# A two-layer transformer block on eight cores: loads in another order, the MLP residual through TensorE, and two stage ends left out

### What does this kernel compute?

```python
def _ln(x, g, b): ...                       # layer norm, eps 1e-5
# layer 0 attention: x is (8, 2048, 1024) f32, 16 heads of 64
Q = _ln(x @ Wq + bq, gq, betaq)
K = [0; _ln(x @ Wk + bk, gk, betak)];  V = [0; _ln(x @ Wv + bv, gv, betav)]
phi_Q = tanh(Q @ Wfq + bfq) + 1;  phi_K = tanh(K @ Wfk + bfk) + 1
score = softmax(mean over rows of Qh / 8, against Kh)     # one probe per head
KV = einsum(phi_K * score, V);  Ksum = sum(phi_K * score)
a = _ln(phi_Q @ KV / (phi_Q @ Ksum + 1e-6), ga, ba)
out = a + (gelu(a @ W1 + b1) @ W2 + b2) + x               # W1 1024x4096
x = layernorm(x + out)
# layer 0 FFN: all operands to blockwise fp4 (blocks of 16) and back
x = layernorm(x + fp4(silu(fp4(x) @ fp4(w_gate).T) * (fp4(x) @ fp4(w_up).T)) @ fp4(w_down).T)
# layer 1 attention: causal softmax, 16 heads, weights attn_W (1024x3072)
x = layernorm(x + softmax_causal(q k / 8) v @ out_W + out_b)
# layer 1 mixing: shifted token mix, sigmoid(xr W_r) * (relu(xk W_k)^2 W_v)
x = layernorm(x + r * (k_act @ W_v.T))
```

### What was edited?

Wk is loaded once all of x has been transposed, and Wv later. W2's cast is cut into 32 pieces, three after each of the weight tiles 5 to 15. A weight tile's result now stays in one buffer for all tiles, so that it waits for the store of the tile before. Eleven weight tiles run beside Q, K and V, six beside the features of K, two before the attended rows, and 49 in the MLP. W1's load stands in GpSimd's program before the load of tile 18. The MLP's residual a goes into the PSUM sum by a product of the transposed a with the identity, and x is loaded again over the buffer of a, and added twice with the sum. The last down projection has the transposes of the FFN weights between its loads, the first two FFN inputs are rounded before its sums, and the stage ends around FFN, the transposes of x and layer 1's queries are gone: weights are loaded after the last gate product, and x is transposed by DMA instead of TensorE. Queries and keys go by blocks of rows, four banks instead of three. The buffers G1, G2 and G4 swap roles in layer 1.

```diff
-        ORDER = ("mlp", "ffn", "x2t", "qkv", "attn", "oproj", "mix")
+        ORDER = ("ffn", "qkv", "attn", "oproj", "mix")
...
-        WQ_AT = {("mlp", tc): range(8 + 15 * tc if tc else 13, 23 + 15 * tc) for tc in range(QC)}
+        WQ_AT = {("mlp", tc): range(16 + 13 * tc if tc else 19, 29 + 13 * tc) for tc in range(QC)}
         WST = [XST[:, :], ROT[:, :].bitcast(F32)]
+
+        def staging(k):
+
+            return 0 if k in (8, 9, 10) else k % 2
+
+        def staged_last(k):
+
+            return next((j for j in range(k - 1, -1, -1) if staging(j) == staging(k)), None)
...
-        XQT = [BIG[:, 67584 + i * 1024:68608 + i * 1024] for i in range(2)]
+        XQT = [KVN[:, :], BIG[:, 67584:68608]]
...
+                    if k2 == 0:
+                        for j in range(4):
+                            for ft in range(FT):
+                                tt = tc * 4 + j
+                                last = h.matmul(DB[j][ft // 4][:, ft % 4 * 128:ft % 4 * 128 + 128],
+                                                blk(G1, ft, T, tt * 128, tt * 128 + 128), ident[:, :],
+                                                start=False, stop=False)
...
-            ends("mlp")
-
-            begin(e, "ffn")
...
-                    if i >= 2:
-                        e.wait_ge(ac.at("ffn", "silu", i - 2))
+                    e.wait_ge(ac.at("ffn", "silu", i - 2) if i >= 2 else dv.at("mlp", "sum", 12 + (0, 1, 3)[i]))
...
-            ends("ffn")
-
-            begin(e, "x2t")
-            transposes("x2t", TT, lambda i, j: blk(G2, i, D, j * 128, j * 128 + 128), lambda i: None)
-            ends("x2t")
-            begin(e, "qkv")
-            e.wait_ge(w_ld.at("qkv"))
-            e.wait_ge(row_ld.at("qkv"))
+
+            e.wait_ge(l0_ld["awqk"].at("all"))
             for i in range(64):
-                qk, t, qc = i // 32, i // 4 % 8, i % 4
-                if i >= 3:
-                    e.wait_ge(dv.at("qkv", "qk", i - 3))
-                chain([PS[i % 3][:, :]],
-                      [blk(G3, 8 * qk + ft, 1024, t * 128, t * 128 + 128) for ft in range(FT)],
-                      [[blk(G1, ft, T, qc * CW, qc * CW + CW)] for ft in range(FT)]
+                qk, qc, t = i // 32, i // 8 % 4, i % 8
+                if i < 4:
+                    e.wait_ge(ac.at("ffn", "silu", 95))
+                    e.wait_ge(dv.at("ffn", "h", 95))
+                else:
+                    e.wait_ge(dv.at("qkv", "qk", i - 4))
+                e.wait_ge(x2_tr[qc].at("all"))
+                chain([PS[i % 4][:, :]],
+                      [blk(QKW, 8 * qk + ft, 1024, t * 128, t * 128 + 128) for ft in range(FT)],
+                      [[blk(G4, ft, T, qc * CW, qc * CW + CW)] for ft in range(FT)]
...
+                    if k:
+                        e.wait_ge(qw_st[(k - 1) % 2].at(k - 1))
                     h.tensor_tensor(q, x, mag, op=ALU.subtract).then_inc(*dv.inc("wx", k))
                     after()
-                    if k >= 2:
-                        e.wait_ge(qw_st[k % 2].at(k - 2))
-                    h.tensor_tensor(grp(dst), grp(q), spread(64), op=ALU.mult).then_inc(*dv.inc("wq", k))
...
-                    if n < 32 and n % 4 == 2:
+                    if n < 44 and n % 4 == 2:
...
-                if tt % 3 == 2:
-                    weight_tiles(range(8 + tt // 3, 9 + tt // 3))
+                if tt in (1, 4, 7, 9, 12, 14):
+                    weight_tiles(range(11 + tt * 6 // 15, 12 + tt * 6 // 15))
...
+            weight_tiles(range(17, 19))
...
-            for tt in range(TT):
-                a = blk(G2, tt, D)
-                e.wait_ge(a_tr[tt // 4].at("all"))
-                e.wait_ge(bc_ld.at("a"))
-                h.tensor_tensor(a, a, BCT[0][:, :], op=ALU.mult).then_inc(*dv.inc())
-                after()
-                h.tensor_tensor(a, a, BCT[1][:, :], op=ALU.add).then_inc(*dv.inc())
-                e.wait_ge(x_ld[tt % 2].at("at", tt))
-                after()
-                h.scalar_tensor_tensor(a, rot(tt % 2), 2.0, a, op0=ALU.mult, op1=ALU.add
-                                       ).then_inc(*dv.inc("at", "r", tt))
...
+                if tc == QC - 1:
+                    quant_input(0)
+                    quant_input(1)
...
+                    e.wait_ge(xr_ld[tc].at("all"))
                     for half in range(2):
                         r = blk(G2, tt, D, half * 512, half * 512 + 512)
-                        h.tensor_tensor(r, DB[j][half], r, op=ALU.add).then_inc(*dv.inc("mlp", "sum", tt))
+                        h.scalar_tensor_tensor(r, r, 2.0, DB[j][half], op0=ALU.mult, op1=ALU.add
+                                               ).then_inc(*dv.inc("mlp", "sum", tt))
...
-            normalize(QC - 1)
-            weight_tiles_stored(range(66, 68))
-            ends("mlp")
...
+                    if tt == 0 and j == 0:
+                        normalize(QC - 1)
...
-                if k >= 2:
-                    e.wait_ge(dv.at("wx", k - 2))
-                h.dma_start(out=WST[k % 2][:, 0:w], in_=src[t * 128:(t + 1) * 128, c:c + w]
-                            ).then_inc(*qw_ld[k % 2].inc(k))
+                if staged_last(k) is not None:
+                    e.wait_ge(dv.at("wx", staged_last(k)))
+                h.dma_start(out=WST[staging(k)][:, 0:w], in_=src[t * 128:(t + 1) * 128, c:c + w]
+                            ).then_inc(*qw_ld[staging(k)].inc(k))
 
             def weight_tile_out(k):
                 src, t, dst, dt, c, w = WQT[k]
                 e.wait_ge(dv.at("wq", k))
-                h.dma_start(out=dst[dt * 128:(dt + 1) * 128, c:c + w], in_=BCT[k % 2][:, 0:w]
+                h.dma_start(out=dst[dt * 128:(dt + 1) * 128, c:c + w], in_=QSC[:, 2048:2048 + w]
...
+            def w2_casts(i0, i1):
+                for i in range(i0, min(i1, 32)):
+                    h.dma_start(out=dram["w2scr"][i * 128:(i + 1) * 128, :],
+                                in_=dram["W2"][i * 128:(i + 1) * 128, :]).then_inc(*w2_cast.inc("all"))
+
+            def x_again(c):
+                for tt in range(c * 4, c * 4 + 4):
+                    e.wait_ge(a_tr[c].at("all"))
+                    h.dma_start(out=blk(G2, tt, D), in_=dram["x"][tt * 128:(tt + 1) * 128, :]
+                                ).then_inc(*xr_ld[c].inc("all"))
             l0_x(0)
-            l0_x(1)
             l0_weight("Wq", WAB)
             l0_row("bq", 0)
-            for i in range(2, TT):
+            for i in range(1, TT):
                 l0_x(i)
             l0_row("bk", 1)
+            weight_tile_in(0)
+            weight_tile_in(1)
+            e.wait_ge(x_tr[TT - 1].at("x"))
             l0_weight("Wk", G3[:, 0:8192])
-            l0_weight("Wv", G3[:, 8192:16384])
-            weight_tile_in(0)
-            for k in range(0, 8):
-                weight_tile_in(k + 1)
+            for k in range(68):
                 weight_tile_out(k)
-                if k == 3:
+                if k == 1:
+                    l0_weight("Wv", G3[:, 8192:16384])
+                    broadcast("v", ("gv", "betav"))
+                if k == 4:
                     e.wait_ge(mm.at("p", 15))
                     l0_weight("Wfk", WAB)
...
-                    for i in range(4):
-                        h.dma_start(out=dram["w2scr"][i * 1024:(i + 1) * 1024, :],
-                                    in_=dram["W2"][i * 1024:(i + 1) * 1024, :]).then_inc(*w2_cast.inc("all"))
...
+                if 5 <= k < 16:
+                    w2_casts(3 * k - 15, 3 * k - 12)
+                if k == 8:
+                    e.wait_ge(mm.at("p", 31))
+                    l0_row("bfk", 1)
+                if k == 10:
+                    e.wait_ge(mm.at("p", 47))
+                    l0_weight("Wfq", G2[:, 8192:16384])
+                    e.wait_ge(dv.at("v", TT - 1))
+                    weight_tile_in(11)
+                if k == 16:
+                    e.wait_ge(mm.at("fk", TT - 1))
+                    l0_weight("W1", G4, 4, MLP, "W1a")
+                    e.wait_ge(mm.at("kv", "all"))
+                    l0_weight("W1", GV, 4, MLP, "W1b", 4)
+                    row("mlp", "b2_row")
+                if 19 <= k < 23:
+                    x_again(k - 19)
+
+                if k in (8, 9):
                     weight_tile_in(k + 1)
-                weight_tile_out(k)
-            e.wait_ge(mm.at("fk", TT - 1))
-            l0_weight("W1", G4, 4, MLP, "W1a")
-            for k in (11, 12):
-                e.wait_ge(qw_st[k % 2].at(k))
-            broadcast("a", ("ga", "ba"))
-            e.wait_ge(mm.at("kv", "all"))
-            l0_weight("W1", GV, 4, MLP, "W1b", 4)
-            row("mlp", "b2_row")
-            for i in range(TT):
-                if i >= 2:
-                    e.wait_ge(dv.at("at", "r", i - 2))
-                h.dma_start(out=rot(i % 2), in_=dram["x"][i * 128:(i + 1) * 128, :]).then_inc(*x_ld[i % 2].inc("at", i))
-            e.wait_ge(dv.at("at", "r", TT - 1))
```

(118 more changed lines are left out.)

89 lines of the change are left out of this document (20 added, 69 removed).

### What does the profiler show before the change?

One profiled execution on the slowest core, in us unless ns is written; L12 is line 12 of the kernel. 1 busy time (PEld: TensorE's weight loads), 2 busy tenths in 40 slices (PEclk: granted clock), 3 DMA queues, 4 the chain that ended last, 5 costly groups with the idle time before them and its releaser, 6 DMA issues.

```text
span 2672.9 us, 28603 instructions; the slowest of 8 cores (2642.4 to 2672.9 us)
## 1 busy us (share of the span) xinstructions
PE 2029.0 (76%) x9436; PEld 847.9 (32%) x9436; DVE 1757.6 (66%) x2609; ACT 699.6 (26%) x970; POOL 237.7 (9%) x419
## 2 busy tenths in 40 slices
PE   1862898899088595935899999859988888764867
PEld 0320334444033242412344444434432222222333
DVE  0641868467888988877788888724446566444675
ACT  0331332370030211201111111210038887301212
POOL 3010001001101010100000000010012222200000
PEclk9885999899599797977999999969999998887988
DMA  9888322937216153497321112160020000551001
GB/s 153 160 113 121 73 40 77 156 61 199 84 67 213 67 179 102 143 194 140 70 44 38 38 38 43 44 99 1 1 32 1 1 1 1 86 99 36 32 32 63
DMA packets 279090, 209.78 MB, mean 78 GB/s; under 512 B 225570, under 2 KB 225826, under 8 KB 277666
## 3 DMA queue, kind: packets, MB, share of 16 engines
q0 software_dynamic: 35296, 103.32, 18.8%
q1 hardware_dynamic: 243650, 104.63, 18.0%
HBM read 175.41 MB, written 38.27 MB: 80 GB/s over the span
## 4 chain that ended last, share of the span: by engine, by line
DVE 37%; PE 33%; issue 7%; DMA 7%; ACT 6%; SPq 4%; another core or an unknown queue 3%; POOL 1%; DVEq 1%; ACTq 0%; POOLq 0%
PE ps L263 28%; ACT BIG L668 5%; DVE BST L762 4%; DVE QSC L747 3%; DVE QG L730 3%; DVE bct L751 2%; PE ps L491 2%; DMA ROT<-x2scr 2%; SPq L1262 2%; DVE BIG L1101 2%; DVE QSC L743 2%; DVE QSC L740 2%; DVE XST L745 1%; DVE XST L738 1%
## 5 line engine op out<-in xcount | busy, mean ns | idle before, releaser
L263 PE MATMUL ps<-BIG 128*128 128x512 f16 (+1 forms) x6336 | 1435.8, 388 | 555.6 <-DVE BIG L953 141.6
L263 PEld LDWEIGHTS ps<-BIG 128*128 128x128 f16 x6336 | 624.9, 100 | 1348.2 <-issue 705.6
L668 ACT ACTIVATE BIG<-ps 128x1024 f16<-128x1024 f32 (+1 forms) x320 | 262.2, 934 | 56.7 <-PE ps L475 56.1
L403 PE MATMUL ps<-BIG 128*128 128x512 f16 x1024 | 221.7, 379 | 4.6 <-DVE QG L733 1.1
L491 PE MATMUL ps<-BIG 128*128 128x512 f16 (+3 forms) x640 | 183.5, 370 | 33.9 <-POOL BIG L1244 16.3
L632 ACT ACTIVATE BIG<-ps,b_s 128x512 f16<-128x512 f32 x128 | 87.4, 686 | 434.4 <-PE ps L263 434.1
L403 PEld LDWEIGHTS ps<-BIG 128*128 128x128 f16 x1024 | 99.9, 98 | 126.3 <-issue 6.4
L475 PE MATMUL ps<-BIG 64*128 64x512 f16 (+3 forms) x640 | 119.8, 366 | 13.9 <-ACT BIG L668 11.4
L563 ACT ACTIVATE BST<-BST,EPSC 128x1 f32<-128x1 f32 x96 | 28.1, 293 | 317.9 <-DVE BST L782 143.8
L1063 DVE RECIPROCAL XST<-XST 128x512 f32<-128x512 f32 x32 | 107.3, 3353 | 3.3
L1244 POOL TENSOR_TENSOR BIG<-BIG,trimask_s 128x256 f16<-128x256 f16 x128 | 84.2, 670 | 233.8 <-ACT BIG L668 232.7
(11 more groups left out here) (174 smaller groups left out, 2010.8 us busy)
## 6 DMA issues: line engine op xcount, KB each, us to landing
BIG<-w2scr SPq DMA_DIRECT2D x128, 256.0 KB, 3.9
wgoA<-bct POOLq DMA_DIRECT2D x44, 256.0 KB, 2.4
w2scr<-W POOLq DMA_DIRECT2D x4, 2048.0 KB, 63.2
BIG<-W POOLq DMA_DIRECT2D x8, 1024.0 KB, 32.3
y<-BIG SPq DMA_DIRECT2D x16, 512.0 KB, 2.7
XST<-w_gate POOLq DMA_DIRECT2D x11, 512.0 KB, 4.8
ROT<-w_gate POOLq DMA_DIRECT2D x11, 512.0 KB, 4.6
XST<-w_up POOLq DMA_DIRECT2D x11, 512.0 KB, 4.6
```

The lines of the kernel that those rows point to most:

```text
L263: last = h.matmul(bank, lhs[j], rhs[j][b], start=(j == 0), stop=(j == n - 1 and extra is None))
L403: last = h.matmul(DB[j][half], blk(G3, k2, 512, j * 128, j * 128 + 128), blk(WAB, k2 % 8, 1024, half * 512, half * 512 + 512), start=(k2 = ...
L668: h.activation(prob(n)[:, :, q0:512], PSW[n % 2][:, :].rearrange("p (h c) -> p h c", c=512)[:, :, q0:512], AF.Exp).then_inc(*ac.inc("attn" ...
```

### How long did it take before?

| what | value |
|---|---|
| median of 3 runs | 2668.15 us |
| the profiled execution's own time | 2674.44 us |
| its span on the slowest core (others from 2642.4) | 2672.9 us |
| TensorE busy | 2029.0 us (76%) |
| VectorE busy | 1757.6 us (66%) |
| ScalarE busy | 699.6 us (26%) |
| mean granted TensorE clock of that core | 0.89 |

### What was expected?

Four places were taken to bound the kernel: the key projection's wait, VectorE's work in the MLP, the first FFN input and the turn to layer 1. 60 + 51 + 55 + 45, about 210 us, gave 2458 us, range 2400 to 2520.

### Faster or slower?

Change in run time: -5.2%.

The changed kernel is faster: a median of 2533.55 us over all 4 runs (lowest 2526.45) beside 2669.81 us before, ratio 0.948 with the 95% interval 0.9444 to 0.9517. That is about 139 us of 2668 (0.052 x 2668). The other three took 2526.45 to 2539.52 us after and 2667.19 to 2671.47 before.

The account below looks back on a forecast made before the run.

Parts of the forecast that it names:

- W2's cast: Projections: spreading the bulk casts that hold the DMA engines while the key projection waits should return about 60 us.
- the FFN, forecast to stay as it is: Dense FFN: claimed to stay as it is, like attention and the mixing stage.
- The residual on TensorE: MLP: the residual's three operations per row tile go to TensorE's identity product; about 50 us leave VectorE.
- The wait for weight tile 18: Before the attended rows: tile 18's load, issued behind all of W1, makes VectorE wait; about 50 us taken back.
- Six tiles out of the MLP: MLP, paced by VectorE: six of 55 weight tiles move ahead, about 8.5 us each, 51 us gained.
- The first FFN input: FFN start: TensorE's 60.9 us wait should nearly vanish, with inputs and weight chunks prepared during the last down projection: 55 us.
- The turn to layer 1: Turn to layer 1: loses its stage ends, TensorE transposes and a 20.2 us wait for a bias row: about 45 us.
- The single result buffer: 68 weight tiles: each waits for the store before; at 4 us lost each, 272 us go, about 2730 us; slower 0.02.

### Why was the prediction wrong in size and right in direction?

The forecast was 2458 us, 210 us of gain; the chip gave about 139. The largest single cause of the gain is W2's cast, spread over the projections: with it put back in four pieces the kernel takes 2597.95 us, 0.9722 of the kernel before instead of 0.948. VectorE's work for the residual, taken out of the stretch ahead of the first MLP sum, is the next, 44.4 us. The shortfall has three parts. Its main cause is the FFN weight transposes, put between the loads of W2: they stretch the MLP's last block, so that of the 51 us that six weight tiles fewer were to save in the MLP 18.9 came. With only 128 rows of each weight chunk transposed, a quarter or half of that work, the kernel takes 2501.11 us. The second is TensorE's wait for the first FFN input, forecast as 55 us of gain, most of which ran beside VectorE's own work: 25.7 came. The third is the FFN, forecast to stay as it is, which took 22.4 us more. Against these, a loss forecast as 50 us came to 29.6.

- **W2's cast, forecast 60 us: the mechanism is right, the closeness of the number partly luck.** The key-value product ends 55.8 us earlier. Before, ScalarE waited for transposed queries while the four casts were in flight (core 0, 60 to 330 us):

```profile
ACT BIG L588 <- DMA BIG<-BIG: 75.9, 1, 75.9
```

With the four bulk casts put back alone, it ends at 482.8 us instead of 410.4, 72.4 us later, and the kernel takes 2597.95 us. The cast was thus worth more than 60, and the other edits of that stretch cost part of it; the forecast had put the four weight tiles moved there at nothing.
- **The residual on TensorE, forecast 50 us: nearly right.** The time from the last attended row to the first MLP sum fell by 44.4 us; with 41.8 us of like work given back to VectorE it is 156.2 us instead of 109.6, and the kernel takes 2578.97.
- **The wait for weight tile 18, loaded behind W1, forecast 50 us of loss: the wait is right, its price is not.** VectorE waits 42 to 45 us there. The stretch to the last attended row grew by 29.6 us, of which two weight tiles moved into it are about 18.6 (9.3 us each by their start times). Before the change VectorE stood still in that stretch anyway, waiting for TensorE (core 0, 460 to 745 us):

```profile
DVE STAT L893 <- PE ps L373: 33.7, 10, 17.6
```

After it, 14.0 us of that are left, so the new wait in part replaced the old one. With the two tiles moved behind the attended rows, and the wait gone, the first MLP sum came only 6 us earlier after the key-value product: the wait for TensorE grew back to 36.6 us. Loading tile 18 earlier left the wait with the store of tile 17, 37.4 us. The forecast charged a wait in full although another engine paced the same stretch. This error made the forecast gain smaller, not larger.
- **Six tiles out of the MLP, forecast 51 us: wrong, 18.9 us.** This is the step that failed most. On core 0 the second and third blocks take 135.0 and 129.8 us from sum to sum instead of 153.4 and 148.6, about the 17 us that two tiles were forecast to be worth. The last block takes 174.0 instead of 154.0. The forecast did not ask what the FFN weight transposes would do in the stretch where they were put, nor did it charge that block for the rounding of two FFN inputs that the change moved ahead of its sums.

SyncE's queue on core 0 after, in that block (start us, us; the first two transposes, the last one and the first input), and VectorE beside it (the first input's rounding from its first to its last operation, the second input's first operation, the sums):

```profile
997.44 7.39 SPq L1241 DMA_TRANSPOSE BIG<-wgoA  x1
...
1005.97 14.09 SPq L1241 DMA_TRANSPOSE BIG<-wgoA  x1
...
1091.30 4.50 SPq L1241 DMA_TRANSPOSE BIG<-wgoA  x1
1095.90 1.26 SPq L1247 DMA_TRANSPOSE KVN<-ROT  x1
```

```profile
1069.50 1.22 DVE L915 TENSOR_REDUCE QG<-BIG 128x64 f32<-128x1024 f16 x1
...
1074.18 1.23 DVE L929 TENSOR_TENSOR ROT<-QSC,QG 128x1024 f16<-128x1024 f16 x1
1099.16 1.22 DVE L915 TENSOR_REDUCE QG<-BIG 128x64 f32<-128x1024 f16 x1 [23.75 <-DMA KVN<-ROT]
...
1104.97 4.87 DVE L951 SCALAR_TENSOR_TENSOR BIG<-BIG,ps 128x512 f16<-128x512 f16 x8
```

From 997.4 to 1095.9 us the queue carries twelve transposes, 8.5 us apart on the mean, with the W2 loads between them. Before the change eight of them stood in the last block too, but behind the last load of W2, and no sum waited for an input behind them. Now TensorE waits 35.7 us for W2 on this core. VectorE has the first FFN input rounded at 1075.4 us; its transpose is issued only at 1095.9, and VectorE waits 23.75 us before it may round the second, and only then adds the sums. That wait and the two roundings (5.9 and 5.8 us) against two tiles less (18.6) account for most of the block's 20 us more. Each engine's wait hides the other's: with the transposes put behind the W2 loads, which ends TensorE's wait for W2, 11 us were gained, with the second input rounded behind the sums 4, and with both 12, since the first input still stood behind eight transposes. Transposing only 128 rows of each chunk brought 28 us and 2501.11 us: VectorE's wait fell to 3.3 us and the last block of core 0 to 145.6.

- **The first FFN input, forecast 55 us: wrong, 25.7 us.** TensorE's wait of 60.9 us did vanish, but it had begun long before VectorE was ready. Before the change, on core 0 (start us, us):

```profile
1159.26 1.90 PE L410 MATMUL ps<-BR,ones_b_s 1*128 1x512 f16 x8
1222.02 15.77 PE L263 MATMUL ps<-BIG 128*128 128x512 f16 x64 [60.86 <-DMA BIG<-ROT]
```

```profile
1196.68 4.87 DVE L953 TENSOR_TENSOR BIG<-ps,BIG 128x512 f16<-128x512 f32 x8
```

TensorE stopped at 1161 us, and VectorE, still at its tiles, began the last sums at 1196.7 and ended them at 1201.6. About 40 of the 60.9 us were VectorE's tiles and sums, which belong to the last MLP block and would have run without that wait; some 20 lay behind the sums. That fits the run with only 128 rows of each chunk transposed: with the waits for W2 and the first input all but gone, the first FFN sum still comes 58.8 us after the last MLP sum, 27 us less than the 86.0 before, so ending the waits was worth about 27 us here, not 55.
- **The turn to layer 1, forecast 45 us: 43.3 us there, but 22.4 us lost in the FFN before it, which was forecast to stay as it is.** The new loads of layer 1's query and key weights run beside the hidden transposes of the FFN's last row tile, for which TensorE waits 20.2 us on core 0. Holding the loads back until these transposes have landed returns the FFN to 454.1 us (452.6 before the change) and costs more: the first query comes 33.5 us after the FFN instead of 3.6. So the forecast was right on the turn itself and put its price in the FFN at nothing. In the profiled execution a smaller part of the FFN's loss is clock (below): 478.6 to 485.8 us on cores 4 to 7, 467.8 to 471.4 on cores 0 to 3.
- **The single result buffer, named as the way to slower, costs little in the MLP.** On core 0, waits for a tile's store come to 6.4 us in the whole MLP, all in the last block; with tile 18 loaded ahead of W1, where the store of tile 17 stands behind W1's load, one such wait took 37.4 us.

As to the shared transfers, the Trainium skill's page "DMA: Bandwidth & Descriptors", section "Issuing engines are not separate DMA queues", says that transfers started by different engines run on the same 16 DMA engines and interleave. The trace agrees: on core 0 after, GpSimd's 512 KB loads of weight tiles into XST took a median of 4.6 us to land from 925 to 997 us, ahead of SyncE's transposes, and 10.8 from 997 to 1096, beside them (two loads each).

What stays open: how the 28 us split between the transposes' time in SyncE's queue and their load on the DMA engines. Transposes issued from a second queue were not tried. The same page of the Trainium skill, section "Silent corruption: two transposing streams in flight at once", warns that two streams of transposes in flight together can silently corrupt each other; no run here shows it.

### What carries over to other kernels?

Add up stages from one engine's events, not from the waits of several engines: TensorE's wait and VectorE's work in the same stretch are one time, and a wait is worth only what is left when the next engine's pace is taken off. When transfers are moved into a busier stretch, ask what stands behind them in their queue; here the first FFN input stood behind twelve transposes, and three reorderings gained at most 12 us where less transposing gained 28. Work that is moved costs time where it lands, too: here weight tiles and FFN inputs that left one stage came out as time in another. Bulk transfers that nobody needs yet are best cut into pieces and placed between those that somebody waits for: here that was the largest single gain.

### What did the hardware show that was not expected?

In the profiled run after, from 1180 to 1260 us, cores 4 to 7 had a granted clock of 0.81 while cores 0 to 3 ran the same FFN products at 1.00. Cores 5 and 0 in that stretch (busy us and count of TensorE, its weight loads, VectorE, ScalarE and GpSimd, then TensorE's granted clock, the DMA engines' share, GB/s):

```profile
1180.00:1260.00 80.00, 79.57 (x319) 34.26 (x318) 62.47 (x97) 16.52 (x23) 0.00 (x0) 0.81 0.21 44
```

```profile
1180.00:1260.00 80.00, 75.56 (x372) 35.89 (x371) 69.51 (x107) 14.03 (x21) 0.00 (x0) 1.00 0.15 34
```

Core 5 began 319 matmuls, core 0 372. The Trainium skill's page "TensorE: Matmul & The Clock Gate", section "Seeing it yourself", tells of a current limit that takes a whole die to 13/16, which is 0.81. The trace agrees in the value and in that it struck one die; no run here shows what brings it on.

A chunk transpose of 512 rows in SyncE's queue took from 6.30 to 14.09 us on core 0 after the change, between W2 loads; the trace does not show why one took 14.09 us where the next longest took 8.13. With the chunks put behind the W2 loads, eight of them took 49.10 us, about 6.1 each.
